# A transformer block in fp32: scores as fp32 products on two row tiles of TensorE, six stages a round apart, instead of bf16 splits and three stages

## The diff under test

The program is written anew. Rounds stay one sequence each; what a round does is now spread over six stages (`pre`, `first`, `pro`, `core`, `post`, `experts`) that work on six sequences at a time, each engine follows one flat list of steps, and the program is unrolled over all rounds.

Scores are fp32 products of 8 or 9 rows: even heads on partitions 0 to 8, odd heads on 64 to 72 (two row tiles), each into its own bank of a pair of PSUM banks. Full attention has no maxima: a ninth row of the queries subtracts each query's own squared length less 52. The causal core still makes its scores twice; the maxima side is masked by TensorE with products on half arrays, and the exponentials' side isn't masked: GpSimd zeroes the probabilities of later keys. Maxima and exponentials take 1024 columns at a time from the pair. Score banks are a ring of two pairs, all other products a ring of four banks. Centring and the heads' squared lengths are products on TensorE.

```diff
-Q_TERMS, K_TERMS = "hhmmlh", "hmhmhl"
-            def query_side(g, u):            # full and causal: bf16, 96 rows
-                    mm(ps..., ident_b[:], masks_b[:, QMASK, 0:heads * P]...)     # causal
-                    mm_onto(ps..., q_stack[0:ROWS, pair, c * P:(c + 1) * P], k_stack[0:ROWS, pair, :, 0:keys])
-            def transpose_max(g):            # 4 a group, 16 a core
-            def key_side(g, u):              # full and causal: bf16, 98 rows
...
+LAG = {"load": -1, "pre": 0, "first": 1, "pro": 2, "core": 3, "post": 4, "experts": 5}
+ORDER_A = {
+    "pe": "cpv1 f0 cq0 cot1 f1 cq1 zt u0 f2 cq2 lat at u1 f3 cq3 q y u2 d0 f4 cq4 xc lt u3 fpv0 f5 cq5 k u4 d1 f6 xt fot0 "
+          "mt f7 v bzt hs u5 u6 d2 lg fpv1 ck0 ck1 bt u7 fot1 ck2 d3 ck3 cpv0 ck4 ck5 cot0",
+    "dve": "p_mom wtc1 cmax0 p_norm cmax1 cdiv1 f_mom cmax2 l_mom f_norm cmax3 l_norm y1 rq d0 cmax4 xc_cp wtf0 cmax5 rk d1 xm "
+           "fdiv0 d2 wtf1 route d3 fdiv1 wtc0 cdiv0",
+    "act": "f0 f1 zt u0 f2 at u1 f3 u2 f4 lt sqx u3 f5 u4 f6 xt mc v bzt sh f7 u5 u6 ck0 ck1 bt u7 ck2 ck3 ck4 ck5",
+    "pool": "p_rstd f_rstd l_rstd f_nat f_xz y_rms rqa acc rka csel0 csel1 csel2 xmid f_val csel3 csel4 csel5",
+    "sp": "xload qd fx kd md fs keep",
+}
+ORDER_B = { ... }                            # the same for band rounds
+N_SIDE = 4
+PAIR_OF, SIDE_OF = banks(PAIR_USERS, 2), banks(SIDE_USERS, N_SIDE)
...
+        S = [ctx.enter_context(nc.psum_tensor(f"pair{i}", [P, 2, 512], F32)) for i in range(2)]
+        R = [ctx.enter_context(nc.psum_tensor(f"side{i}", [P, 512], F32)) for i in range(N_SIDE)]
...
+                elif name[:4] == "csel":                                 # GpSimd
+                    u = int(name[4:])
+                    half, part = divmod(u, 3)
+                    pool.wait_ge(exped, 6 * n + u + 1)
+                    block_ = probs_c0[:, half, part * V:(part + 1) * V, 0:P] if part < 2 else probs_c1[:, half, :, :]
+                    nc.gpsimd.affine_select(block_, block_, [[0, V if part < 2 else 2 * V], [1, P]], ALU.is_ge, zero, base=0,
+                                            channel_multiplier=-1).then_inc(selected, 1)
...
+                if name[0] == "f" and name[1:].isdigit():                # TensorE
+                    u = int(name[1:])
+                    if u == 0:
+                        pe.wait_ge(f_ready, 16 * 6 * (n + 1))
+                    ps = take(name, n)
+                    for kc in range(TC):
+                        for i in range(2):
+                            last = mm(ps[:, i, kc * T:(kc + 1) * T], f_keys[rows(i, True), u, kc * P:(kc + 1) * P],
+                                      f_queries[rows(i, True), u, :])
...
+                elif name[:3] == "cpv":
+                    half = int(name[3])
+                    pe.wait_ge(selected, 6 * n + 3 * (half + 1))
...
+                elif name[:2] == "cq":
...
+                    if u < 4:
+                        j0, nj, c = 2 * u, 2, 1
+                    else:
+                        j0, nj, c = 4 * (u - 4), 4, 0
+                    w = P * (c + 1)
+                    for h in range(2):
+                        for i in range(2):
+                            half = slice(i * HALF, (i + 1) * HALF)
+                            mm(ps[:, i, :].rearrange("p (j k) -> p j k", k=w)[:, :, c * P:(c + 1) * P], halves_b[half, h, :],
+                               qmask_b[half, h, 0:nj * P].rearrange("p (j k) -> p j k", k=P), start=h == 0, stop=h == 1)
+                    for j in range(nj):
+                        for i in range(2):
+                            last = mm(ps[:, i, j * w:(j + 1) * w], c_queries[rows(i, False), n % 2, j0 + j, c * P:(c + 1) * P],
+                                      c_keys[rows(i, False), n % 2, j0 + j, 0:w], start=False, stop=j == nj - 1, over=True)
...
+                elif name[:2] == "ck":
...
+                    for j in range(nj):
+                        for i in range(2):
+                            last = mm(ps[:, i, j * w:(j + 1) * w], c_keys[rows(i, True), n % 2, j0 + j, kc * P:(kc + 1) * P],
+                                      c_queries[rows(i, True), n % 2, j0 + j, kc * P:T])
```

More of the change, by code:

```diff
@@ L30 @@
 B, T, D = 32, 256, 128
+N = 2 * B
 P = 128
@@ L106 @@
[L106 to L149, removed]
@@ L152, in rounds @@
[L152 to L195, removed]
@@ new lines @@
+STAGE = {}
+for _stage, _names in (
+        ("load", "xload"),
+        ("pre", "f_mom f_rstd f_norm f_nat f_val f_xz xc xc_cp sqx hs sh fx fs bzt bt"),
+        ("first", "f0 f1 f2 f3 f4 f5 f6 f7 fpv0 fpv1 wtf0 wtf1 fot0 fot1 fdiv0 fdiv1 xmid bs bmax bexp bpt bra"),
+        ("pro", "p_mom p_rstd p_norm zt lat l_mom l_rstd l_norm q rq rqa lt k rk rka v qd kd"),
+        ("core", "cq0 cq1 cq2 cq3 cq4 cq5 mt mc md ck0 ck1 ck2 ck3 ck4 ck5 csel0 csel1 csel2 csel3 csel4 csel5 "
+                 "cpv0 wtc0 cot0 cdiv0"),
+        ("post", "cpv1 wtc1 cot1 cdiv1 at y y1 acc y_rms xm xt lg route"),
+        ("experts", "u0 u1 u2 u3 u4 u5 u6 u7 d0 d1 d2 d3 keep")):
+    for _n in _names.split():
+        STAGE[_n] = _stage
@@ new lines, with steps @@
+for _order in (ORDER_A, ORDER_B):
+    _order["dve"] = _order["dve"].replace("cmax", "cq")
+def steps(engine, r):
+    order = ORDER_A if r - LAG["first"] < B else ORDER_B
+    for name in order[engine].split():
+        n = r - LAG[STAGE[name]]
+        if 0 <= n < N and not (name in FULL_ONLY and n >= B) and not (name in BAND_ONLY and n < B):
+            yield name, n
+ROUNDS = range(LAG["load"], N + LAG["experts"])
+PAIR_USERS = {f"f{u}" for u in range(8)} | {f"cq{u}" for u in range(6)} | {f"ck{u}" for u in range(6)} | {"bs"}
@@ new lines, with banks @@
+SIDE_USERS = set("fpv0 fpv1 fot0 fot1 xc hs bzt bt bpt bra zt lat q lt k v mt cpv0 cpv1 cot0 cot1 at y xt lg".split())
+SIDE_USERS |= {f"u{k}" for k in range(8)} | {f"d{e}" for e in range(E)}
+def banks(users, n_banks):
+    place, order = {}, []
+    for r in ROUNDS:
+        for use in steps("pe", r):
+            if use[0] in users:
+                i = len(order)
+                place[use] = (i % n_banks, order[i - n_banks] if i >= n_banks else None)
+                order.append(use)
+    return place
@@ L275, in build @@
-        f_buf, c_buf = stack_buffers("full", 1), stack_buffers("causal", 2)
-        maxima = sb("maxima", [P, NP, TC, 2], BF16)
-        probs = sb("probs", [P, 2, TC, V, T])
-        values_f, values_c = sb("values_f", [P, TC, H, QUAD]), sb("values_c", [P, TC, H, QUAD])
-        wt_sb = sb("wt_sb", [P, 2, T])
-        rsum = sb("rsum", [P, G, TC, V])
-        att_f, att_c = sb("att_f", [P, TC, H, HD]), sb("att_c", [P, TC, H, HD])
+        x_in = sb("x_in", [P, 3, TC, D])
+        stats, mv = sb("stats", [P, TC, 6]), sb("mv", [P, TC, 2])
@@ L283, in build @@
+        qk = sb("qk", [P, 2, T])
+        c_keys, c_queries = sb("c_keys", [P, 2, NJ, T]), sb("c_queries", [P, 2, NJ, T])
+        maxima = sb("maxima", [P, TC, H])
+        max_t = sb("max_t", [H, T])
+        probs_c0 = sb("probs_c0", [P, 2, 2 * V, T])
+        probs_c1 = sb("probs_c1", [P, 2, 2 * V, P])
         att_t = sb("att_t", [P, T])
-        y1 = sb("y1", [P, TC, D])
-        sq = sb("sq", [P, TC, D])
+        y1, y_sq = sb("y1", [P, TC, D]), sb("y_sq", [P, TC, D])
+        ms, ms_eps, rrms = sb("ms", [P, TC]), sb("ms_eps", [P, TC]), sb("rrms", [P, TC])
@@ L309, in build @@
-        SQ, SK, WT, TR, SIDE, EX = bank[0:2], bank[2:4], bank[4], bank[5], bank[6], bank[7]
-        tr_max = TR[:, 256:512].bitcast(BF16)
-        consts_loaded, masks_ready = sem("consts_loaded"), sem("causal_masks_ready")
-        loaded, consts_ready, zeroed, ones_set = sem("weights_loaded"), sem("consts_ready"), sem("zeroed"), sem("ones_set")
-        x_loaded, x_moved = sem("x_loaded"), sem("x_moved")
-        full, causal = Core("full", sem), Core("causal", sem)
-        f_n, c_n, b_n = Norm("full", sem), Norm("causal", sem), Norm("band", sem)
@@ new lines, in build @@
+        for u in range(2 * G):
+            freed[f"f{u}"] = lambda n, u=u: (probs_f_done, 2 * G * n + u + 1)
+        for u in range(6):
+            freed[f"cq{u}"] = lambda n, u=u: (maxed, 6 * n + u + 1)
+            freed[f"ck{u}"] = lambda n, u=u: (exped, 6 * n + u + 1)
+        for i in range(2):
+            freed[f"fpv{i}"] = lambda n, i=i: (wtf_sb, 2 * n + i + 1)
+            freed[f"fot{i}"] = lambda n, i=i: (att_f_done, 2 * n + i + 1)
+            freed[f"cpv{i}"] = lambda n, i=i: (wtc_sb, 2 * n + i + 1)
+            freed[f"cot{i}"] = lambda n, i=i: (att_c_done, 2 * n + i + 1)
@@ new lines, in build @@
+        for k in range(2 * E):
+            freed[f"u{k}"] = lambda n, k=k: (relu, 2 * E * n + k + 1)
+        for e in range(E):
+            freed[f"d{e}"] = lambda n, e=e: (biased, E * n + e + 1)
+        for name, signal in (("xc", xc_sb), ("hs", sh_sb), ("zt", zt_sb), ("lat", lat_done), ("q", q_read), ("lt", lt_sb),
```

(254 more changed lines are left out.)

1312 lines of the change are left out of this document (479 added, 833 removed), and 13 rows, old and new, of tables (ORDER_B, ROUND_B).

## The computation

```python
x = x + _L0_attn_a_ref(_layernorm(x))      # 16 heads of 8: "full"
x = x + _L0_ffn_ref(_layernorm(x), ...)    # "causal" and the experts
x = x + _L0_attn_b_ref(_layernorm(x), W)   # one head, |q - k| <= 64: "band"
x = x + _L0_ffn_ref(_layernorm(x), ...)

# attn_a
x_centered = xh - jnp.mean(xh, axis=1, keepdims=True)
corr = softmax(einsum('bthd,bThd->bhtT', x_centered, x_centered))
out = einsum('bhtT,bThd->bthd', corr, xh)
# in ffn: latent attention, then the expert of the highest logit
scores = where(causal, einsum('bhqd,bhkd->bhqk', q, k) / np.sqrt(8), -inf)
out = einsum('bhqk,bhkd->bhqd', softmax(scores), v)
h = relu(einsum('btd,ehd->bteh', x, W1) + b1)
y = einsum('bteh,edh->bted', h, W2) + b2   # all 4 experts, then a one-hot sum
```

## Baseline

| | |
|---|---|
| time, median of 3 runs | 3188.85 us (3186.58 to 3194.77) |
| the profiled execution: its own time, its span | 3189.66 us, 3187.9 us |
| TensorE products, weight loads | 2878.4 us (90%), 2046.9 us (64%) |
| VectorE, ScalarE, GpSimd | 2396.6 us (75%), 1771.9 us (56%), 271.9 us (9%) |
| row maxima on VectorE, 1280 of 512 columns | 838.3 us, 686 ns each |
| exponentials on ScalarE, 1280 of 512 columns | 709.5 us, 596 ns each |
| causal scores with the maxima rows (98 partitions), TensorE | 284.3 us |
| full scores, for maxima and for exponentials, TensorE | 170.0 us, 162.6 us |
| granted clock of TensorE | 0.99 of full speed |
| DMA | 97.23 MB, engines 11% busy |

### Profiler output for the unedited kernel

The page is one execution under the profiler, slowest core; times in us unless marked ns, Lnnn a source line. Parts: engine busy times, 40 slices in busy tenths (PEclk is TensorE's granted clock), DMA queues, the critical chain, the costliest instruction groups (busy, mean ns, idle before and its releaser), DMA issues.

```text
span 3187.9 us, 71338 instructions
## 1 busy us (share of the span) xinstructions
PE 2878.4 (90%) x23488; PEld 2046.9 (64%) x23488; DVE 2396.6 (75%) x7305; ACT 1771.9 (56%) x4001; POOL 271.9 (9%) x394
## 2 busy tenths in 40 slices
PE   3899999999999999999999999999999999999987
PEld 1466666666666666666666666666666676666665
DVE  5888888888888888888887777777777777777762
ACT  2566666666666666666665545555555555555443
POOL 0000000000000000000000000011001010100000
PEclk8999999999999999999999999999999999999998
DMA  2111111111111111111110110000000000000000
GB/s 75 41 34 37 32 37 32 37 32 36 33 35 34 35 34 35 35 34 35 33 36 23 28 27 25 26 21 21 26 26 26 25 26 23 19 26 26 26 23 5
DMA packets 194823, 97.23 MB, mean 30 GB/s; under 512 B 21392, under 2 KB 194256, under 8 KB 194384
## 3 DMA queue, kind: packets, MB, share of 16 engines
q1 hardware_dynamic: 194768, 96.50, 11.4%
HBM read 8.34 MB, written 4.19 MB: 4 GB/s over the span
## 4 chain that ended last, share of the span: by engine, by line
PE 62%; DVE 21%; issue 6%; SPq 4%; ACT 3%; DMA 3%; DVEq 0%; POOL 0%; ACTq 0%; POOLq 0%
PE bank L969 49%; DVE maxima L746 7%; PE bank L973 6%; SPq L375 4%; PE bank L1017 3%; PE bank L1062 3%; DMA k_raw_causal<-part_l_causal 2%; ACT probs L512 2%; DVE y_b L664 2%; DVE k_stack_causal L729 2%; DVE acc L674 1%; DVE qk_c L932 1%; DVE rope_a L929 1%; DVE sqr L836 1%; DVE sq L835 1%
## 5 line engine op out<-in xcount | busy, mean ns | idle before, releaser
L746 DVE TENSOR_REDUCE maxima<-bank 128x2 bf16<-128x512 f32 (+1 forms) x1280 | 838.3, 686 | 154.9 <-PE bank L973 91.5
L512 ACT ACTIVATE probs<-bank 128x512 f32<-128x512 f32 x1280 | 709.5, 596 | 223.3 <-PE bank L969 125.0
L477 ACT ACTIVATE hidden<-bank,b 128x256 f32<-128x256 f32 x1024 | 428.9, 470 | 373.6 <-PE bank L969 366.4
L969 PE MATMUL bank<-masks_b,ident_b 128*128 128x256 bf16 (+1 forms) x1536 | 482.9, 314 | 119.3 <-DVE maxima L746 73.5
L969 PE MATMUL bank<-xm_t,w 128*128 128x256 f32 x2048 | 541.1, 389 | 26.0 <-DVE y_b L664 19.2
L969 PE MATMUL bank<-w,hidden 128*128 128x128 f32 x4096 | 520.0, 281 | 15.9 <-ACT hidden L477 8.6
L969 PEld LDWEIGHTS bank<-w,hidden 128*128 128x128 f32 x4096 | 484.2, 193 | 65.1 <-ACT hidden L477 34.5
L969 PEld LDWEIGHTS bank<-xm_t,w 128*128 128x128 f32 x2048 | 360.5, 191 | 79.0 <-DVE y_b L664 26.6
L969 PEld LDWEIGHTS bank<-masks_b,ident_b 128*128 128x128 bf16 x1536 | 148.3, 97 | 301.2 <-DVE maxima L746 136.1
L435 POOL TENSOR_TENSOR rstd<-var_eps,minus_half 128x2 f32<-128x2 f32 x192 | 133.0, 693 | 1897.4 <-DVE var_eps L686 1897.4
L973 PE MATMUL bank<-k_stack_causal,q_stack_causal 96*128 96x256 bf16 (+1 forms) x1024 | 289.7, 328 | 0.0
(11 more groups left out here) (131 smaller groups left out, 3876.7 us busy)
## 6 DMA issues: line engine op xcount, KB each, us to landing
q_stack_causal<-part_h_causal SPq DMA_DIRECT2D x192, 64.0 KB, 2.6
k_raw_causal<-part_h_causal SPq DMA_DIRECT2D x192, 64.0 KB, 2.6
q_stack_causal<-part_m_causal SPq DMA_DIRECT2D x128, 64.0 KB, 2.6
k_raw_causal<-part_m_causal SPq DMA_DIRECT2D x128, 64.0 KB, 2.7
q_stack_full<-part_h_full SPq DMA_DIRECT2D x96, 64.0 KB, 2.6
k_raw_full<-part_h_full SPq DMA_DIRECT2D x96, 64.0 KB, 2.6
x_in<-in_x SPq DMA_DIRECT2D x32, 128.0 KB, 2.1
q_stack_full<-part_m_full SPq DMA_DIRECT2D x64, 64.0 KB, 2.6
```

Of the source, the lines that this page charges most:

```text
L477: last = nc.scalar.activation(hidden[:, e % 2, j, :], ps[:, i * T:(i + 1) * T], ACT.Relu, bias=b_1[:, e * J + j:e * J + j + 1])
L512: nc.scalar.activation(probs[:, g % 2, kc, 2 * i0:2 * (i0 + pairs), q0:T], SK[idx % 2][:, 0:2 * pairs * w].rearrange("p (v q) -> p v q", q=w),
L746: nc.vector.reduce_max(maxima[:, 2 * g + i0:2 * g + i0 + pairs, c, :], SQ[idx % 2][:, 0:2 * pairs * keys].rearrange("p (i v k) -> p i v k" ...
L969: return nc.tensor.matmul(o, lhs_t, rhs, start=start, stop=stop)
```

## Timing with the edit

Slower: a run takes 24.2% more time than it did.

| | before | after |
|---|---|---|
| time, median | 3191.81 us (4 runs) | 3967.18 us (3951.65 to 3980.6, 4 runs) |
| ratio, 95% interval | | 1.2424 [1.2369, 1.2479] |
| span of the profiled execution | 3187.9 us | 3978.9 us |
| granted clock of TensorE, mean over the span | 0.99 | 0.839 |
| TensorE busy | 2878.4 us | 3670.1 us |

The change made the kernel 24% slower. (One correction to the description of the change: the ninth row of the queries subtracts the squared length and a further 52.)

The account below looks back on a forecast made before the run. The prediction took TensorE, busy 90% of the span, as the bound. It summed 3189 + 150 net work - 106 maxima waits + 130 new wait + 40 filling - 150 staging to about 3250 us, range 2940 to 3620.

Parts of the forecast that it names:

- The wait behind GpSimd's masking: At each round's start, the second causal weighted sum waits for the last exponential and GpSimd's masking: perhaps 2 us, 130 us in all.
- TensorE's sum of work: TensorE's net work over the kernel: 1300 us come, 1000 us of groups and 150 us of transposes go, +150 us.
- fp32 scores: New score products on TensorE: 1070 us if two row tiles run side by side, 1210 us if loads don't overlap; 1150 taken.
- masks: New masking products on half arrays of TensorE: 100 us added.
- centring and head sums: New products on TensorE for centring and the heads' sums: 50 us added.
- The doubt whether weight loads of two row tiles overlap: Score products on TensorE: if loads don't overlap each other, 10240 of them need 1210 us.
- The idle time: TensorE's waits: 310 us before, 106 behind maxima mostly going, 130 of new wait and 40 of filling coming, 150 hidden.
- filling and draining: Filling and draining the six stages adds some 40 us.
- deeper staging: Spreading the rounds over six stages hides perhaps 150 us of other waits and gaps.
- The 106 us of waits for maxima: TensorE's idle time behind the maxima in the kernel before, 106 us, mostly goes.
- The strongest way to the other side: Tiles overlap products and loads fully and TensorE has hardly a wait: about 3000 us; faster was given 0.43.
- The remark that tiles which don't overlap at all: If the score products' two row tiles don't overlap at all, the kernel takes over 4000 us.

## Looking back

### Why the prediction was wrong

**The wait behind GpSimd's masking was forecast well and its second price missed.** The prediction gave 2 us a round and 130 us for the weighted sum that opens a round right behind the last exponential; it measured 1.9 us and 124.7 us. With the sum moved behind the round's first score products and the rows filled, the kernel took 3258.8 in place of 3428.9 us: 170 us, of which 111 us are idle time of TensorE and about 56 us, by the mean clock of the two runs, are the clock that falls after some of the gaps. Moved alone, with thin rows, it gave 185 us (3781.8 us) and the clock only rose from 0.839 to 0.860. So the gap is the second cause, not the first. The two edits together leave 67 us to the kernel before: 120 us more busy time of TensorE and 52 us less idle time.

**TensorE's sum of work was right at full clock, in part because two terms made up for each other.** With rows filled and the wait gone, TensorE is busy 2998.3 us, 120 us more than the 2878.4 of the kernel before; the prediction said 150. Of what comes, fp32 scores were forecast at 1150 us and measured at 294.6 + 276.1 + 265.6 + 142.4 + 135.4 = 1114 us; masks were forecast at 100 and measured at 100.6 + 77.1 = 178 us. With the forecast 50 us for centring and head sums that is some 1340 us instead of 1300, so by the difference some 1220 us must have gone instead of 1150; this part wasn't split up. The doubt whether weight loads of two row tiles overlap is settled. One load of the scores' 128 fp32 columns lasts 187 ns in a tile and one of the experts' 192 ns on the whole array, but the busy time of loads comes to 314.2/4096 = 77 ns a load in the tiles and 489.9/4096 = 120 ns on the whole array, so the tiles' loads overlap each other more. Of the Trainium skill, the page "TensorEngine Tiling (Array Packing)", section "Key Properties", says that tiles can load and multiply in parallel, and this trace agrees.

**The idle time was forecast too small.** The prediction took 310 us of idle time before, less 106 for the maxima, plus 130 for the new wait and 40 for filling and draining, less 150 that deeper staging was to hide: 224 us. The 106 us of waits for maxima went. The 150 us didn't: in the kernel with rows filled, where the clock hides little, TensorE stands idle for 3426.5 - 3057.7 = 369 us, and with the later sum for 3256 - 2998 = 258 us, 70 us of it for `xm` (the row that the experts' input waits for) and 65 us for the latent's normalisation. Without the clock's loss and with the wait in place, the changed kernel would take 3979 - 640 = about 3340 us (an estimate), inside the range and 90 us above the forecast. So the missing term of the clock put the time outside the range, and the staging term alone would not have.

**The strongest way to the other side** was that the tiles overlap fully and TensorE hardly waits, 3000 us. The tiles did overlap, and with the clock up the kernel still took 3258.8 us: the new products are as much work as the old ones, and the waits that staging was to hide stayed. The remark that tiles which don't overlap at all would cost over 4000 us comes near the measured time for a reason that isn't the measured one: a sum that fits is no proof.

### What to carry to other kernels

Before products of few rows are put on a TensorE-bound path, price them at both clock levels: here products of 8, 9 or 16 rows cost the engine its clock even at 92% busy. Where the contraction is short, try filling the rows up: zeros from 8 and 9 rows to 63 and 64 were enough here and cost no TensorE time. Two things weren't tried: filling up to 32 rows, which would keep the tile of 32 and so tell rows from tile, and spreading the thin products among thick ones. And after any change, look first at whether untouched groups changed their time and at the granted clock, before looking for waits.

### What the runs showed of the hardware that I had not expected

- The granted clock fell from 2.4 to 1.2 GHz in stretches that were busy without a break (4.00 of 4.00 us, windows at 1302 to 1310 us of the kernel with the later sum), behind mostly products of 8 and 9 rows, and rose behind products of 128 rows.
- With 63 and 64 rows it fell only behind gaps: each of 49 falls (and of 16 with the later sum) had more than 1 us of idle time in the 6 us up to it. With 8 and 9 rows and the later sum, 90 of 165 falls had less than 0.1 us. In 12 of the 16 the idle time was 1.56 to 1.57 us.
- Products filled up with rows of zeros hold the clock up: 0.975 with 63 and 64 rows, most of them zero, against 0.839 with 8 and 9. Rows and size of tile changed together.
- It isn't tied to fp32 or to two row tiles side by side: bf16 products cut from 96 to 16 rows brought the clock from 0.99 to 0.826.
- Two row tiles overlap weight loads as well as products: 66 to 70 ns a record of 128 fp32 columns, against 127 ns on the whole array, and 77 ns of the loads' busy time each, against 120 ns.
